# A two-layer Flamingo block: the passage from layer 0 to layer 1 rebuilt by halves of the rows

## The diff under test

- Layer 0's feed-forward part goes by halves of the rows, half outermost. ScalarE stores one piece once, as turns (argument over 2 pi); VectorE rounds it and subtracts (two passes), ScalarE takes the sine with the scale of a turn, VectorE adds in place from PSUM, and the relu brings the bias. GpSimd's clip and the second store are gone. The pieces lie in four slots of the second buffer of probabilities.
- The angle constants and the gated output bias are computed before the last row block of layer 0's attention is normed.
- Layer 1's loads are issued as soon as X is updated; GpSimd does all the splits, and the scale of the query weights moves into the store of the queries.
- The first keys are projected between the pieces of the second half. The first half's norm for layer 1 (Ln and Exp and one Newton step in place of square root and reciprocal) and the first queries come before the second half's pieces are finished; the second half's norm, its transpose, the value weights, the value bias and the start of the outputs go into the step of the first scores.
- The integer weights of the last part become floats by thirds in later steps.

```diff
         PU = sb("PU", [P, 2, UNITS, SPAD])
+        FZ = PU[:, 1, :, :].rearrange("p u k -> p (u k)")[:, 0:FZN * 3 * 512]\
+            .rearrange("p (n s c) -> p n s c", n=FZN, s=3)
         PH = sb("PH", [P, 2, UNITS * P], F32R)
...
@@ -361,7 +365,7 @@
                 sel[:, 0:GH].rearrange("p (h o) -> p h o", o=1).to_broadcast([P, GH, P]), ALU.mult)
 
         HALVES = (range(0, NT // 2), range(NT // 2, NT))
-        LN_TILES = [range(NT)] * 3 + [HALVES[0], HALVES[0], HALVES[1], HALVES[1]]
...
+            sp.wait_ge(s_x0, NT)
+            all_blocks(sp, reload, nothing, load_block, nothing, lambda: sp.wait_ge(g_x, NT))
...
-            sp.wait_ge(s_xn, 2 * NT)
+            sp.dma_start(wkraw[:, :], wk1).then_inc(s_wkl, 16)
             load_turned(0)
-            sp.dma_start(wkraw[:, :], wk1).then_inc(s_wst, 16)
             sp.dma_start(WQ8[:, :], wq1).then_inc(s_wst, 16)
             sp.dma_start(wvraw[:, :, :], wv1T).then_inc(s_wst, 16)
             sp.dma_start(woraw[:, :, :], wo1).then_inc(s_wst, 16)
...
-            pool.wait_ge(s_xn, 2 * NT)
+            pool.wait_ge(s_wkl, 16)
+            pool.tensor_copy(WKH[:, :], wkraw[:, :]).then_inc(s_wk, 1)
             pool.wait_ge(s_wk, 1)
             pool.tensor_tensor(WKL[:, :], wkraw[:, :], WKH[:, :].bitcast(F32), ALU.subtract)\
                 .then_inc(s_wk, 1)
-            pool.wait_ge(s_cth, 1)
-            pool.tensor_tensor(CTL[:, :], RAW[:, 0:SPAD], CTH[:, :].bitcast(F32), ALU.subtract)\
-                .then_inc(s_ctl, NC)
-            for n in range(8):
-                pool.wait_ge(s_red, n + 1)
-                if n:
-                    pool.wait_ge(s_dv, n)
-                pool.tensor_scalar(ff[:, n % 3, 2, :], ff[:, n % 3, 1, :], PI_DOWN, -PI_DOWN, ALU.min,
-                                   ALU.max).then_inc(s_dv, 1)
-            pool.wait_ge(s_wst, 16 * 7)
-            pool.tensor_copy(bvrow[:, :, :], bco[:, 2, :].rearrange("p (g o) -> p g o", o=1)
-                             .to_broadcast([P, PAIRS, P])).then_inc(s_bv, 1)
-            pool.wait_ge(s_raw, 32)
-            pool.tensor_copy(CNH[:, :, :], RAW[:, :].rearrange("p (t c) -> p t c", c=P))\
-                .then_inc(s_cnh, NK)
-            pool.wait_ge(s_cnh, NK)
-            pool.tensor_tensor(CNL[:, :, :], RAW[:, :].rearrange("p (t c) -> p t c", c=P),
-                               CNH[:, :, :].bitcast(F32), ALU.subtract).then_inc(s_cnl, NK)
...
 
             for c in range(NC):
+                split_turned(0, c)
+            for c in range(NC):
                 split_keys(0, c)
             split_queries(0)
+            pool.wait_ge(s_wst, 16 * 6)
+            pool.tensor_copy(bvrow[:, :, :], bco[:, 2, :].rearrange("p (g o) -> p g o", o=1)
+                             .to_broadcast([P, PAIRS, P])).then_inc(s_bv, 1)
+            pool.wait_ge(s_raw, 32)
+            pool.tensor_copy(CNH[:, :, :], RAW[:, :].rearrange("p (t c) -> p t c", c=P))\
+                .then_inc(s_cnh, NK)
+            pool.wait_ge(s_cnh, NK)
+            pool.tensor_tensor(CNL[:, :, :], RAW[:, :].rearrange("p (t c) -> p t c", c=P),
+                               CNH[:, :, :].bitcast(F32), ALU.subtract).then_inc(s_cnl, NK)
...
-            pe.wait_ge(s_xnt, 4)
-            pe.wait_ge(s_ff, 16 * 7)
+            def first(n):
+
+                half, f = n // FC0, n % FC0
+                pe.wait_ge(s_xnt, 3 + half)
+                if n >= FC0:
+                    pe.wait_ge(s_q, n - FC0 + 1)
+                pe.matmul(PS[:, n % FC0, :], W1[:, f * P:(f + 1) * P],
+                          XNT[:, 512 * half:512 * half + 512], start=True, stop=True).then_inc(s_h, 1)
 
             def second(n):
 
-
-                f, half = n // 2, n % 2
+                half, f = n // FC0, n % FC0
                 pe.wait_ge(s_act, n + 1)
...
+                for t in range(4):
+                    last = pe.matmul(PS[:, 4 + half, t * P:(t + 1) * P],
+                                     FZ[:, n % FZN, 2, t * P:(t + 1) * P], W2[:, f, :],
+                                     start=(f == 0 and t == 0), stop=(f == FC0 - 1),
                                      skip_group_check=True)
...
+                last.then_inc(s_f2, 1)
+
+            def values_weights(n):
+
+                if n == 0:
+                    pe.wait_ge(s_wst, 16 * 6)
+                    pe.wait_ge(s_x0, 2 * NT)
+                else:
                     pe.wait_ge(s_voe, 2)
                 for g in range(4 * n, 4 * n + 4):
                     for r in range(2):
...
+
+            def values_bias():
+
+                pe.wait_ge(s_bv, 1)
+                pe.wait_ge(s_voe, 3)
+                for g in range(PAIRS):
+                    last = pe.matmul(PS[:, 4, 0:P], bvrow[:, g, :], woraw[:, g, :], start=(g == 0),
+                                     stop=(g == PAIRS - 1))
+                last.then_inc(s_bvo, 1)
...
+            def first_keys(c):
+                if c == 0:
+                    pe.wait_ge(s_wk, 2)
+                    pe.wait_ge(s_xnt, 4)
+                if c >= 2:
+                    pe.wait_ge(s_ke, c - 1)
+                project_keys(0, c, 6 + c % 2)
+
+            pe.wait_ge(s_ff, 16 * 7)
+            transpose_tensor(pe, 0, 1, 6)
+            first(0)
+            first(1)
+            transpose_tensor(pe, 1, 2, 7)
+            first(2)
+            first(3)
+            for n in range(FC0):
+                second(n)
+                first(FC0 + n)
+                first_keys(n)
+            pe.wait_ge(s_ke, NC - 1)
+            transpose_tensor(pe, 0, 3, 6)
 
             def project_queries(j):
                 g, b = j % PAIRS, j // PAIRS
                 if j == 1:
                     pe.wait_ge(s_qe, 1)
+                if g == 0 and b == B // 2:
+                    pe.wait_ge(s_xnt, 6)
                 if j < 4:
...
+            pe.wait_ge(s_xnt, 5)
+            pe.wait_ge(s_wst, 16 * 6)
             project_queries(0)
+            for n in range(FC0, 2 * FC0):
+                second(n)
...
+                        if i == -1 and name in ("k0", "k1", "k2"):
+                            [lambda: values_weights(0), lambda: values_weights(1), values_bias][int(name[1])]()
+                        if i == -1 and name == "s3":
+                            transpose_tensor(pe, 1, 4, 6)
+                            pe.wait_ge(s_bo, 1)
...
             ln_scalar(a, 1)
+            ln_scalar(a, 2)
             a.wait_ge(s_th, 2)
             a.activation(trig[:, 4:6, :], trig[:, 2:4, :], ACT.Sin).then_inc(s_ths, 1)
...
+
+            def store_turns(n):
+                f = n % FC0
+                a.wait_ge(s_h, n + 1)
+                a.activation(FZ[:, n % FZN, 0, :], PS[:, n % FC0, :], ACT.Identity, scale=0.1 / (2 * PI),
+                             bias=trig[:, 8, f:f + 1]).then_inc(s_z, 1)
+
+            def sines(n):
+                a.wait_ge(s_red, n + 1)
+                a.activation(FZ[:, n % FZN, 0, :], FZ[:, n % FZN, 1, :], ACT.Sin, scale=-TURN_DOWN)\
+                    .then_inc(s_sin, 1)
+
+            def relus(n):
+                f = n % FC0
+                a.wait_ge(s_q, n + 1)
+                if n >= FZN:
+                    a.wait_ge(s_f2, n - FZN + 1)
+                a.activation(FZ[:, n % FZN, 2, :], FZ[:, n % FZN, 1, :], ACT.Relu,
+                             bias=fcol[:, 0, f:f + 1]).then_inc(s_act, 1)
+
+            def store_values_weights(n):
                 a.wait_ge(s_vo, n + 1)
                 a.activation(VO[:, 8 * (n // 2):8 * (n // 2) + 8, :]
                              .rearrange("p (g r) m -> p g r m", r=2)[:, :, n % 2, :],
...
+            def ln_log(k):
+                cols = slice(LN_TILES[k][0], LN_TILES[k][-1] + 1)
+                a.wait_ge(s_var, k + 1)
+                a.activation(rstd[:, cols], std[:, cols], ACT.Ln).then_inc(s_lnv, 1)
+                a.wait_ge(s_lnv, k - 2)
+                a.activation(rstd[:, cols], rstd[:, cols], ACT.Exp, scale=-0.5).then_inc(s_std, 1)
+
+            transpose_scalar(a, 1, 0, 6)
+            a.wait_ge(s_th, 4)
+            store_turns(0)
+            store_turns(1)
+            transpose_scalar(a, 1, 1, 7)
+            sines(0)
+            store_turns(2)
+            sines(1)
+            relus(0)
+            store_turns(3)
+            sines(2)
+            relus(1)
+            store_turns(4)
+            sines(3)
+            relus(2)
+            store_turns(5)
+            sines(4)
+            relus(3)
+            a.wait_ge(s_wst, 16 * 6)
+            store_keys(0, 0, 6)
+            store_turns(6)
+            sines(5)
+            store_turns(7)
+            store_keys(0, 1, 7)
+            sines(6)
+            sines(7)
+            a.preload_act_table_set("natural_log_exp_and_others")
+            store_keys(0, 2, 6)
+            ln_log(3)
+            store_keys(0, 3, 7)
+            relus(4)
+            a.activation(bq8[:, :], bco[:, 0, :], ACT.Copy, scale=SCALE1).then_inc(s_bq, 1)
```

(174 more changed lines are left out.)

178 lines of the change are left out of this document (34 added, 144 removed).

## The computation

```python
x = x + tanh(g_xattn[0]) * L0_xattn(layernorm(x), ctx, picks)     # sparse attention, 64 picks a row
x = x + tanh(g_ffn[0])   * L0_ffn(layernorm(x))
x = x + tanh(g_xattn[1]) * L1_xattn(layernorm(x), ctx, ctx)       # 16 heads of 64, 1601 keys
x = x + tanh(g_ffn[1])   * L1_ffn(layernorm(x))

def L0_ffn(x):                              # 128 -> 512 -> 128
    hidden = x @ W1 + b1
    imag = w_imag * sin(theta + hidden * 0.1)
    phase = cos(theta) * w_real + sin(theta) * w_imag
    return relu(hidden + phase * imag * 0.1) @ W2 + b2

def L1_xattn(query, key, value):
    q, k, v = query @ Wq + bq, key @ Wk + bk, value @ Wv + bv     # in heads of 64
    out = softmax(q @ k.T / 8) @ v
    out = out @ Wo + bo + query
    return (out - mean) * rsqrt(var + 1e-5) * gamma + beta
```

## Where the time went without the edit

| | |
|---|---|
| median time | 1094.91 us (1092.48 to 1096.84, 3 runs) |
| profiled execution | 1092.89 us, span 1091.1 us |
| PE, weight load, DVE, ACT, POOL busy | 983.4, 790.4, 768.0, 722.9, 379.2 us |
| mean granted TensorE clock | 0.942 |

### One profiled run, no edit

The page is one execution under the profiler, slowest core; times in us unless marked ns, Lnnn a source line. Parts: engine busy times, 40 slices in busy tenths (PEclk is TensorE's granted clock), DMA queues, the critical chain, the costliest instruction groups (busy, mean ns, idle before and its releaser), DMA issues.

```text
span 1091.1 us, 19200 instructions
## 1 busy us (share of the span) xinstructions
PE 983.4 (90%) x6613; PEld 790.4 (72%) x6613; DVE 768.0 (70%) x1719; ACT 722.9 (66%) x1554; POOL 379.2 (35%) x509
## 2 busy tenths in 40 slices
PE   5688775465899999999999999999999999999977
PEld 2566563253688888888888888888888888888764
DVE  4877774593476777777767777777677777777775
ACT  3477676453577677777776777777767777777642
POOL 7941210243233325262333435323343532333000
PEclk9689898576699999999999999999999999999998
DMA  4000000302113121221221213121212221112000
GB/s 135 1 2 2 2 2 3 139 0 50 40 41 87 41 56 41 55 68 41 71 56 42 55 41 82 41 71 41 56 41 57 72 51 41 42 40 53 20 1 19
DMA packets 32900, 49.03 MB, mean 45 GB/s; under 512 B 5920, under 2 KB 26656, under 8 KB 32800
## 3 DMA queue, kind: packets, MB, share of 16 engines
q1 hardware_dynamic: 32800, 47.77, 16.8%
HBM read 12.49 MB, written 0.52 MB: 12 GB/s over the span
## 4 chain that ended last, share of the span: by engine, by line
PE 71%; DVE 3%; ACT 1%; issue 1%; DMA 0%; POOL 0%; SPq 0%; DVEq 0%; ACTq 0%
PE PS L971 18%; PE PS L954 12%; PE PS L983 9%; PE PS L991 9%; PE PS L984 9%; PE PS L956 3%; PE PS L1000 2%; PE PS L910 2%; PE PS L912 2%; PE PS L911 2%; PE PS L933 1%; DVE negpart L1679 1%; PE PS L1049 0%; ACT PU L1249 0%; DVE PL L1691 0%
## 5 line engine op out<-in xcount | busy, mean ns | idle before, releaser
L1691 DVE TENSOR_TENSOR PL<-PS,PH 123x512 fp32r<-123x512 f32 (+1 forms) x416 | 284.2, 690 | 190.0 <-ACT PH L1259 187.2
L1259 ACT ACTIVATE PH<-PS 123x512 fp32r<-123x512 f32 (+1 forms) x416 | 246.2, 601 | 213.4 <-PE PS L971 213.4
L971 PEld LDWEIGHTS PS<-ident,PU 128*123 128x123 f32 (+1 forms) x1664 | 237.0, 185 | 54.9 <-issue 24.0
L971 PE MATMUL PS<-ident,PU 128*123 128x128 f32 (+1 forms) x1664 | 261.1, 279 | 3.1 <-ACT PU L1249 2.1
L1679 DVE TENSOR_REDUCE negpart<-PS 128x1 f32<-128x804 f32 x256 | 242.2, 986 | 18.4 <-PE PS L956 17.1
L1249 ACT ACTIVATE PU<-PS,negmax 128x804 f32<-128x804 f32 (+1 forms) x256 | 235.1, 928 | 15.9 <-DVE negmax L1682 15.9
L991 PE MATMUL PS<-PL,CNH 123*128 123x512 f32 (+1 forms) x416 | 192.1, 462 | 0.0
L954 PE MATMUL PS<-KN,QN 64*128 64x402 f32 x768 | 179.5, 368 | 5.1 <-DMA QX<-QN 3.0
L956 PE MATMUL PS<-KX,QX 64*128 64x402 f32 x768 | 178.8, 366 | 0.0
L585 POOL CAST KN<-K 128x402 fp32r<-128x402 f32 x128 | 66.6, 521 | 301.9 <-ACT K L1227 301.9
L954 PEld LDWEIGHTS PS<-KN,QN 64*128 64x128 f32 x768 | 135.5, 190 | 48.9 <-issue 37.3
(11 more groups left out here) (175 smaller groups left out, 1250.2 us busy)
## 6 DMA issues: line engine op xcount, KB each, us to landing
KX<-KN SPq DMA_DIRECT2D x128, 201.0 KB, 3.1
QX<-QN SPq DMA_DIRECT2D x64, 128.0 KB, 2.3
RAW<-in_ctxN SPq DMA_DIRECT2D x4, 832.0 KB, 4.7
RAW<-in_ctxT SPq DMA_DIRECT2D x4, 804.0 KB, 4.4
AT<-in_keys SPq DMA_DIRECT2D x2, 256.0 KB, 3.7
X<-in_x SPq DMA_DIRECT2D x1, 512.0 KB, 5.7
W<-in_w SPq DMA_DIRECT2D x2, 256.0 KB, 4.0
wkraw<-in_wk SPq DMA_DIRECT2D x1, 512.0 KB, 5.2
```

The lines of the kernel that those rows point to most:

```text
L971: last = pe.transpose(PS[0:m, 4 + n % 2, u * P:(u + 1) * P], PU[:, i % 2, u, kt * TK:kt * TK + m], ident[:, :])
L1259: a.activation(PH[0:m, n % 2, :], PS[0:m, 4 + n % 2, :], ACT.Copy).then_inc(s_ph, 1)
L1691: v.tensor_tensor(PL[0:m, n % 2, :], PS[0:m, 4 + n % 2, :], PH[0:m, n % 2, :].bitcast(F32), ALU.subtract).then_inc(s_pl, 1)
```

## On the chip

New time over old: 0.9705, so faster.

The changed kernel takes 1062.15 us (median of 4 runs, 1061.57 to 1063.48), beside 1093.76 us for the kernel before in the same session. The ratio is 0.9705, with a 95% interval of 0.9681 to 0.9729. The profiled execution took 1063.48 us with a span of 1061.7 us.

What follows compares the result with a forecast made beforehand. No engine bounds the changed stretch; a chain through all does. Gain of 37 us at the first score, less about 1 for angle constants and 3 to 4 in score steps: 32 us, 1095 - 32 = 1063 us, range 1053 to 1073.

Steps and rivals of the forecast that it cites:

- what is saved in the passage reaches the end nearly whole: From layer 0's feed-forward norm to layer 1's first score TensorE mostly waits; savings there should reach the end nearly whole.
- The premise: Behind the stretch from layer 0's feed-forward norm to layer 1's first score, PE is busy 9 or more tenths.
- ScalarE's 7.3 us wait for loads: Layer 0's feed-forward part: ScalarE's 7.31 us wait for layer 1's weights before touching the hidden rows goes.
- three passes replace five on the way: VectorE's passes over each of eight pieces: five, a 3.3 us beat, become three, 1.9 us; GpSimd's clip goes.
- the first score comes at 227 to 228 us: Layer 1's first score: 225 us by the estimated chain, plus 2 to 3 for GpSimd's splits under VectorE's passes.
- the bare chain of 225 us: Estimated new chain to layer 1's first score, before the addition for GpSimd: first hidden matmul 193.5, residual 209.5, norm 216.
- mis-sized at 16 us: First half's feed-forward: first hidden matmul at about 193.5, four 2.2 us pieces and 4 us tail to 207, residual 209.5.
- 2 to 3 us aside for GpSimd: Chain to layer 1's first score: 2 to 3 us added because GpSimd's splits run under VectorE's passes.
- 3 to 4 us are given back in the step of the first scores: Layer 1's first score steps: value weights, second norm and output bias between maxima and exponentials cost 3 to 4 us.
- 37 us of gain at the first score: Layer 1's first score: 227 to 228 us instead of 265.12, a gain of 37 us.
- 5 given back: About 1 us for angle constants before layer 0's last row block, and 3 to 4 in the first score steps.
- GpSimd's hold on VectorE, the strongest way to a slower kernel: Back-to-back splits hold VectorE's SBUF passes and, with crowded first score steps, eat all gain: 1096 us; slower 0.02.

## Review

### Why the prediction was right

**The measured outcome and its main cause.** The kernel became 31 us faster (1093.76 to 1062.15 us) because the passage from layer 0's attention to layer 1's first transposed probabilities was one chain through all engines, and shrank from 100.1 to 69.1 us; the steady part behind it, bound by TensorE, took 805 us in both kernels and handed the gain through. No single part explains it. The parts that were run alone or undone alone:

- VectorE's passes over the sine's argument, five a piece before and three after: with two passes put back the passage was 7.5 us longer, the time 1071.19 us.
- Loads issued at the last X update, splits on GpSimd, and the angle constants moved to layer 0's end: these three alone on the old kernel shortened its passage by 8.3 us (1087.11 us beside 1094.21), with GpSimd held until the norm was written, which the changed kernel doesn't do. Loads and splits without the constants gave 3.4 us.
- The overlap of the second half of the rows with layer 1's norm and queries: undone, 6.0 us longer, 1069.68 us.
- The value weights under the first scores: put ahead of the norm too, another 2.5 us by the trace (1073.75 us).

These make 24.3 of the 31.1 us, if they may be added. The other 6.8 were not isolated. By the traces they fit two changes of order: the time from the last X update to layer 1's norm was 9.3 us before, with key projections and a table load in it, and 5.7 with the value weights still ahead of the norm but the keys gone; and from that norm to the first transposed probabilities it was 31.6 us with all rows normed and turned, 28.7 with one half.

**That what is saved in the passage reaches the end nearly whole.** Right, and it is what made the total safe: in nine traced executions the time behind the first transposes lay between 804.8 and 807.0 us, whatever had been done before it. The premise was a little early: TensorE was busy nine tenths only from 300 us on, and 23.19 of 27 us from 273 to 300.

**That ScalarE's 7.3 us wait for loads falls away.** Right in the changed kernel: the first hidden piece is stored 13.0 us after the last X update instead of 20.6. The step missed a condition. Moving the loads alone and giving GpSimd the splits made VectorE stand still instead: eight passes of the norm took 9.48 us in place of 2.14.

**That three passes replace five on the way.** Right in kind and size; the passes took 0.57 + 0.78 + 0.74 us in the mean, where 0.46 + 0.69 + 0.75 were reckoned with. With two of five passes put back the passage grew by 7.5 us.

**That the first score comes at 227 to 228 us.** Too early by 9 us: it came at 236.84, a gain there of 28.3 us, not 37. Against the bare chain of 225 us the 11.8 us are these. Layer 0's last update stood 2.1 us later than before. Of that, 1.5 was there already when the constants began, and in five kernels with the same code up to there it stood anywhere from 184.5 to 189.0 us, so this part can't be put down to the change. Of the other 0.6 (from TensorE's turn of the last sums to that update it took 3.05 us, 2.45 before) half is the constants in VectorE's order and half the last two products, 0.80 us in place of 0.49. The first norm beside GpSimd's split cost 3 us; with GpSimd held back the first hidden store came 2.9 us sooner. The way from the first hidden product to the end of the half's X update was mis-sized at 16 us and measured 21.7 (198.60 to 220.30): the sine of the first piece, ready for its argument at 203.75, waited in ScalarE's queue until 206.68 for the transposed rows of the other half, whose norm VectorE had to write in between; and at its end the update (219.56) waited 0.9 us behind VectorE's passes over a piece of the other half, the products having ended at 218.68. The remaining 1.9 us are not traced to one place. From that update to layer 1's norm it took 5.5 us, not 6.5, and from the norm to the first score 11.0 us, not 9. The norm's four tiles took 2.11 us beside GpSimd's key splits, and the 5.59 us of the second half's products stood ahead of the scores in TensorE's order, to 236.47; with those products put ahead of the norm, whose tiles then took 1.11 us, the way was 9.1 us, as reckoned. The prediction had set 2 to 3 us aside for GpSimd.

**That 3 to 4 us are given back in the step of the first scores.** Mis-sized, and hidden by the clock. From the first score to the first transposes it took 20.0 us after, 20.7 before, so nothing seems given back. But TensorE's granted clock in that step was 0.50 before, where it had idled for 3.03 us ahead of the first score, and 0.91 after, where it had just worked for 5.59 us without a break. An old kernel with its loads moved and GpSimd held, whose step has none of the added work, took 18.5 us at a clock of 0.76. Beside that the changed step is 1.5 us longer at a higher clock: 0.9 in the second half's update and moments ahead of the first maximum (it comes 2.4 us behind the first score, 1.5 there), the rest ahead of the fourth unit. So the added work cost at least 1.5 us, and the clock, which took 2.2 us off the old step, covered it. The clock seems to come with the change: it lay between 0.83 and 0.92 in the five kernels with the new order, between 0.50 and 0.76 in the four with the old. A table load that stands before the first exponential in the old kernel plays no part:

```profile
262.66 1.28 ACT L1249 ACT_TABLE_LOAD   x1
...
268.75 0.93 ACT L1249 ACTIVATE PU<-PS,negmax 128x804 f32<-128x804 f32 x1 [4.81 <-DVE negmax L1682]
```

It ended before the first score (265.12), and ScalarE then waited 4.81 us for the maximum.

So the mechanism of the total was right, and its closeness to the measured one, 32 us beside 31.6, is in part luck: 37 us of gain at the first score where it was 28.3 (30.4 if counted from layer 0's last update), and 5 given back, where the step and the rest together came out 1.1 us shorter, at a clock that the prediction had not reckoned with.

**GpSimd's hold on VectorE, the strongest way to a slower kernel.** The mechanism is real and cost the changed kernel time, but it can hold VectorE only as long as the splits run, some 10 us for the weights and the context, and a later start of them gave only 2.0 us of the passage back. It was far from eating 31 us.

On that mechanism the Trainium skill, SBUF — State Buffer, section "SBUF: two separate sides", says that the port pair which VectorE and GpSimd share is an exclusive lock, held for a whole instruction by whichever starts first, and that a VectorE operation needs it in a 2-port mode, or when it has two SBUF inputs and meets a GpSimd operation that reads SBUF. The traces agree: held passes end with the split beside them (3.48 us for four columns beside one of 3.57), while an addition with one operand in PSUM and one in SBUF took the same 0.68 us beside GpSimd's split of 238.90 to 242.93 us and behind it:

```profile
239.28 0.68 DVE L1649 TENSOR_TENSOR yb<-PS,B 128x512 f32<-128x512 f32 x1
...
243.39 0.68 DVE L1649 TENSOR_TENSOR yb<-PS,B 128x512 f32<-128x512 f32 x1
```

The X update between the two, with both tensors in SBUF, took 3.41 us. The changed kernel's update reads PSUM directly.

### What to carry to other kernels

Where a bound engine waits for one long chain through all others, measure between two marks that every variant has, and check that the rest is constant; then each part of a rebuilding can be priced from one trace. An early load is worth little while the engine that digests it blocks the one whose result is awaited (3.4 us of passage here, 8.3 once the norm and the constants stood clear of it): start GpSimd's long splits behind the last short VectorE pass of the chain, and put small constant work where neither is wanted. Order in a queue is a dependence too: by the trace a store for the second half ahead of the first half's sine held that sine for 2.9 us. And before added work is called free, compare the granted clock of the two stretches: here a step with more work in it came out shorter because TensorE ran at nearly twice the clock.

### What had not been expected of the hardware

The hold does not depend on the size of the held operation: a VectorE pass over 4 columns, 0.17 us alone, took 3.48 us beside GpSimd's split of 1608 columns, and 2.20 us beside the one of 1024. Cut into pieces of 402 columns the same splits left gaps that VectorE used: in the changed kernel its first two passes over the first piece took 0.73 and 1.41 us (0.42 and 0.69 with nothing beside them) where, beside the uncut split, the first alone took 2.83 us.
